# A softplus without the pass for the absolute value, in a gated layer followed by a mixture of experts

## The diff under test

Before, softplus(z) was max(z, 0) + ln(1 + exp(-|z|)): an absolute value from z in PSUM (two halves), an exponential over sp, a logarithm over sp, and a merge on VectorE. Now it is max(min(ln(1 + exp(z)), 44), z): the read of z makes the exponential, the logarithm follows, and the merge takes the minimum and the maximum. The pass over 128 x 1024 values between the two (L480) is left out, and ScalarE's own counter has three marks in a slot and not four.

```diff
+LN_TOP = 44.0
...
-                    def absolute(half):
+                    def exponential(half):
                         eng.wait_ge(z_done, 2 * g + half + 1)
                         if half == 0:
                             need(eng, x2_done, g)
                         cols = slice(2 * half, 2 * half + 2)
-                        return nc.scalar.activation(sp[:, cols], z_view[:, cols, 0:D], ACT.Abs)
+                        return nc.scalar.activation(sp[:, cols], z_view[:, cols, 0:D], ACT.Exp)
...
-                        absolute(0)
+                        exponential(0)
...
-                        own.mark(absolute(1))
+                        own.mark(exponential(1))
                         nc.scalar.activation(cc[:], z_view[:, :, D + N:NZ], ACT.Copy).then_inc(c_copied, 1)
                     if second:
                         norm_x2(1)
                     if first:
                         own.wait()
-                        own.mark(nc.scalar.activation(sp[:], sp[:], ACT.Exp, scale=-1.0))
-                        own.wait()
                         nc.scalar.activation(sp[:], sp[:], ACT.Ln, bias=1.0).then_inc(soft, 1)
...
-                run_slots(eng, slot, own, 4, setup)
+                run_slots(eng, slot, own, 3, setup)
...
                         eng.wait_ge(soft, g + 1)
-                        V.scalar_tensor_tensor(sp[:], z_view[:, :, 0:D], 0.0, sp[:], ALU.max, ALU.add)\
+                        V.scalar_tensor_tensor(sp[:], sp[:], LN_TOP, z_view[:, :, 0:D], ALU.min, ALU.max)\
                             .then_inc(z_free, 1)
```

## The program it belongs to

```python
delta = jax.nn.softplus(x @ W1.T + b1)
Bm = x @ W2.T + b2
Cm = x @ W3.T + b3
dB = jnp.einsum('bld,bln->bldn', delta, Bm)
h = x[..., None] * dB
y = jnp.einsum('bln,bldn->bld', Cm, h)          # y = x * delta * sum_n(Bm * Cm)
...
x = x + attn(layernorm(x))
x = x + ffn(layernorm(x))     # router over 8 experts, top 2; silu(gate) * up, then down, F = 512
```

## Baseline

| | |
|---|---|
| time, median of 2 runs | 1070.68 us (1069.19 to 1072.18) |
| span of the profiled execution | 1069.8 us |
| busy over the span | PE 947.9, DVE 483.1, ACT 459.0, POOL 409.6 us |
| busy in 120 to 200 us (80 us, first stage) | PE 68.15, DVE 61.53, ACT 49.66, POOL 45.25 us |
| busy in 370 to 1069.8 us (699.8 us, second stage) | PE 671.92, DVE 238.68, ACT 259.75, POOL 235.55 us |

### Its profile

One profiled execution on the slowest core, in us unless ns is written; L12 is line 12 of the kernel. 1 busy time (PEld: TensorE's weight loads), 2 busy tenths in 40 slices (PEclk: granted clock), 3 DMA queues, 4 the chain that ended last, 5 costly groups with the idle time before them and its releaser, 6 DMA issues.

```text
span 1069.8 us, 22092 instructions
## 1 busy us (share of the span) xinstructions
PE 947.9 (89%) x5142; PEld 800.8 (75%) x5143; DVE 483.1 (45%) x1498; ACT 459.0 (43%) x945; POOL 409.6 (38%) x446
## 2 busy tenths in 40 slices
PE   4788979889852799999999999999999999999995
PEld 3677767677742688888888888888888888887884
DVE  3668777777865233333333333333333333333331
ACT  4466565755633233333333333333333333333332
POOL 0136546555566033333333333333333333333333
PEclk9999998555565799999999999999999999999998
DMA  3235444444227133333333333333333333333332
GB/s 100 89 110 186 145 137 172 137 177 145 76 106 239 35 52 50 50 53 53 54 50 50 50 55 53 52 50 50 50 52 53 54 51 50 50 50 53 51 53 28
DMA packets 55461, 84.79 MB, mean 79 GB/s; under 512 B 7681, under 2 KB 43522, under 8 KB 55170
## 3 DMA queue, kind: packets, MB, share of 16 engines
q0 software_dynamic: 25584, 35.08, 19.1%
q1 hardware_dynamic: 29842, 49.35, 15.1%
HBM read 39.59 MB, written 44.80 MB: 79 GB/s over the span
## 4 chain that ended last, share of the span: by engine, by line
PE 59%; DMA 4%; issue 3%; ACT 0%; SPq 0%; POOL 0%; ACTq 0%; POOLq 0%; DVE 0%
PE z L1026 14%; PE z L1028 11%; PE z L1027 11%; PE bank L1044 6%; PE bank L1043 5%; PE bank L1045 5%; PE bank L1034 5%; DMA out<-y,idw 3%; PE bank L1010 3%; DMA xg<-sorted_rows 1%; ACT y L969 0%; SPq L911 0%; ACTq L964 0%; POOL out L931 0%; ACT ht L961 0%
## 5 line engine op out<-in xcount | busy, mean ns | idle before, releaser
L931 POOL DMA_INDIRECT out<-y,idw x135 | 210.3, 1558 | 149.2 <-ACT y L969 118.0
L1026 PE MATMUL z<-gate_up_hi,xg_t 128*128 x540 | 225.7, 418 | 13.5 <-issue 9.2
L992 DVE TENSOR_TENSOR h<-h,z 128x512 f32<-128x512 f32 x135 | 92.8, 687 | 318.6 <-ACT h L957 313.6
L1028 PE MATMUL z<-gate_up_hi,xg_t 128*128 x540 | 212.7, 394 | 0.0
L1027 PE MATMUL z<-gate_up_lo,xg_t 128*128 x540 | 211.8, 392 | 0.0
L957 ACT ACTIVATE h<-z 128x512 f32<-128x512 f32 x135 | 80.8, 598 | 293.3 <-PE bank L1034 290.4
L362 POOL DMA_INDIRECT sorted_rows<-rows,pos x128 | 130.2, 1017 | 102.6 <-DVE pos L703 68.5
L1043 PE MATMUL bank<-down_hi,ht 128*128 x540 | 163.0, 302 | 2.0 <-ACT y L969 1.8
L921 POOL COPY idw<-xg 128x9 int32<-128x9 int32 x135 | 26.0, 193 | 333.6 <-DMA out<-y,idw 322.6
L1044 PE MATMUL bank<-down_lo,ht 128*128 x540 | 152.2, 282 | 0.0
L1045 PE MATMUL bank<-down_hi,ht 128*128 x540 | 152.0, 281 | 0.0
(11 more groups left out here) (137 smaller groups left out, 1359.6 us busy)
## 6 DMA issues: line engine op xcount, KB each, us to landing
xg<-sorted_rows SPq DMA_DIRECT2D x135, 132.5 KB, 2.1
x<-x_in SPq DMA_DIRECT2D x16, 512.0 KB, 3.9
out<-x SPq DMA_DIRECT2D x16, 512.0 KB, 2.7
gate_up_raw<-gate_up_in SPq DMA_DIRECT2D x12, 512.0 KB, 5.0
down_raw<-down_in SPq DMA_DIRECT2D x12, 256.0 KB, 5.5
out<-y,idw POOLq DMA_INDIRECT x135, 3.8
sorted_rows<-rows,pos POOLq DMA_INDIRECT x128
gate_up_raw<-gate_up_in SPq DMA_DIRECT2D x2, 1024.0 KB, 5.8
```

The costliest lines, as they stand in the source:

```text
L931: eng.indirect_dma_start(out, bass.IndirectOffsetOnAxis(idw[:, (u - 2) % 4, 0:1].bitcast(u32), 0), y[:, u % 2], None, compute_op=ALU.add). ...
L992: V.tensor_tensor(h[:], h[:], gates[u % 2][1], ALU.mult).then_inc(h_done, 1)
L1026: T.matmul(bank, xg_t[:, u % 2, 0, c], hi[:, w], start=c == 0, stop=False)
L1028: last = T.matmul(bank, xg_t[:, u % 2, 1, c], hi[:, w], start=False, stop=c == DC - 1)
```

## Timing with the edit

Run time went down by 1.1%.

| | before | after |
|---|---|---|
| time, median of 2 runs | 1070.68 us (1069.19 to 1072.18) | 1058.51 us (1056.60 to 1060.42) |
| ratio to before, 95% interval | | 0.9888 (0.9854 to 0.9923) |
| span of the profiled execution | 1069.8 us | 1058.4 us |
| first tile of the second stage reaches TensorE at | 352.61 us | 339.89 us |
| from there to the end | 717.2 us | 718.5 us |

The kernel is 12.2 us (1.1%) faster. In the profiled executions 12.7 us went ahead of the second stage, nearly all of it between the products of the first and the sixteenth round, and the second stage took 1.3 us more. A round is the time from the start of one group's products on TensorE to the start of the next group's. The page of the kernel after gives the busy times and, in 40 slices, the granted clock; ScalarE is busy for 443.4 us and not 459.0, 16 instructions and 15.6 us less.

The account below looks back on a forecast made before the run. The first stage was taken as a ring of waits with no engine full, the second stage as unchanged; 0.65 us over 15 full rounds, 9.8 us, plus a little at the first gave 10 us off: 1060.5 us, range 1055.5 to 1066.5.

Parts of the forecast that it names:

- the one that was named: First stage: the removed ScalarE pass lies on the ring of waits; at most 1.05 us off each of 16 rounds, 16.8 us.
- What the pass is worth: ScalarE in each first-stage round: the removed exponential priced at 1.05 us; its replacement rides on the read of z.
- What VectorE allows: VectorE's subtraction for xt_lo ends at 239.81, products start at 240.45: some 0.64 us before VectorE itself holds the products.
- rival bound, VectorE: VectorE's xt_lo path to the products limits the gain to some 0.64 us per round; no separate chance given.
- The other bound that was named: GpSimd's scatters hold ScalarE for 1.31 us; that ring over two rounds allows about 0.7 us per round.
- The sum: First stage: 0.65 us over 15 full rounds, 9.8 us, and a little at the first: 10 us.
- The strongest way to the other side: Scatter waits and VectorE take over at once, transfers meet another phase, nothing comes off: 1072 us; no separate chance given.
- The link that was named: ScalarE copies xt only after exponential and logarithm; TensorE sits idle 2.27 us for that copy before the router products.

## Looking back

### Why the prediction was right, and where its terms were off

**The time.** 1060.5 us were forecast with a range of 1055.5 to 1066.5; measured were 1058.51. The main cause is the one that was named: the removed pass of 1.05 us stood, in each of 16 rounds, between the read of z and what TensorE and VectorE wait for. With a pass of that size put back just ahead of the logarithm the kernel took 1067.22 us; with the same pass in a gap of ScalarE it took 1061.05 us; the kernel before took 1069.63 us beside them. ScalarE's amount of work is thus not the cost, its place is. Where the wait for the copy of xt held the round before, the length fell from 18.77 to 17.77 us.

**What the pass is worth.** The prediction took 1.05 us. A logarithm that reads what the exponential writes started 1.08 us after it; one that follows an unrelated pass of the same size started after 0.95 us. The Trainium skill, "ScalarE: Activation LUTs", section "Step-by-step: what each stage is for", has the same cost per element for every function; this trace agrees, with 1.05 us for the exponential and 1.06 us for the logarithm over 1024 elements. The exponential on the read of z costs what the absolute value did there: each half takes 0.57 to 0.60 us, before and after.

**What VectorE allows.** This term was mis-sized. The prediction read from "no idle time before it" at the subtraction for xt_lo that VectorE had only the 0.64 us until TensorE took up the products, and put 0.65 us on a round. In fact the common round went from 18.77 to 17.77 us, by 1.00 us. VectorE had been held in two places without a wait marked in the profile: the merge, which waits for the logarithm, started 0.27 us after the start of the instruction before it, and the subtraction, which waits for ScalarE's xt_hi, 1.55 us after the start of the statistics. With the logarithm left out these are 0.13 and 1.32 us, VectorE's own order alone. That is 0.37 us more, and 0.64 + 0.37 = 1.01 us.

**Where it stops.** The prediction had the right rival bound, VectorE, but set it too near. The floor is 17.77 us: TensorE's products and ranks, then 8.3 us of VectorE without a gap. Without the logarithm as well the kernel took 1057.57 us, with the same round of 17.76 us, so the change took 1.00 of its 1.08 us in a common round, and a shorter logarithm finds nothing left there. The other bound that was named, the scatters of GpSimd with 0.7 us per round by an estimate, does not hold the common round: without the logarithm ScalarE still waited 1.12 us for them in one, and yet it was xt_lo that TensorE waited for at the products. It does hold single rounds of the changed kernel. In rounds 9 and 13 ScalarE waited 1.33 and 1.60 us for them, reached the second half of z 0.4 and 0.6 us after it was ready, and the rounds took 18.03 and 18.29 us, no less than before (17.93 and 18.06).

**Which rounds.** The sum took 15 equal rounds. They were not equal. In the two rounds in which the program's loop branches back, VectorE stood for 2.99 and 2.74 us before and 3.86 and 3.22 us after in front of the statistics with no wait that the profile shows, and the two rounds together took 41.87 us before and 42.24 after: no gain. The Trainium skill, "Runtime: NRT & Kernel Launch", section "Instruction fetch mechanics", says that a taken branch can force a fetch of instructions before execution goes on; the place of these gaps fits that, but no run here separates it from another cause. Why the gap grew is open, but in the profiles of all six kernels it ends at nearly the same point, 18.8 to 19.4 us after the start of that round's products, though VectorE comes to it anywhere from 15.0 to 16.5 us: who comes earlier waits longer.

The clock parts the others. TensorE's stretch from the copy of xt to the next products took 5.31 us in the common round before, so that it, and not VectorE, held the products. In four of the 15 rounds a part of it ran nearly twice as fast; these took 17.50 to 18.24 us before, and the change gained 0.48, -0.10, -0.23 and -0.18 us there. Behind the third round, a gain of about 1.00 us stands in four rounds only (the fifth, sixth, eighth and fourteenth). Against that, the first three rounds gained 6.7 us together (54.55 to 47.83), more than three passes; 2.0 us of it is the third round's products, which took 6.97 us up to the ranks behind them and not 8.97, because TensorE did part of them with starts 0.13 us apart and not 0.24. The twelfth round gained 2.08 us, with its products 1.0 us shorter in the same way. So 0.65 us times 15 came near the total because rounds of 1.00 us, rounds of nothing and rounds at another clock averaged to 0.83 us: that the sum came out so well is in part luck. Whether the change brings on the faster clock or chance does is not shown. The second stage gave 1.3 us back, within what single runs of a kernel differ by (1056.60 to 1060.42 us).

**The strongest way to the other side** was that VectorE and the scatters take over at once and nothing comes off. VectorE did take over, but only after 1.00 us in the common round; the scatters did so at once in two of the 15.

**The link that was named.** The prediction told the gain by the copy of xt, for which TensorE sat idle 2.27 us. That wait is real but it is one of two strands. With the copy put ahead of both passes in the kernel before, the wait fell to 0.48 us, and the kernel took 1068.68 us against 1069.63: VectorE's merge, which waited 0.56 us for the logarithm, and xt_lo behind it then held the products. Shortening that wait by 1.8 us was worth 0.36 us in the common round.

### What to carry to other kernels

The longest wait in a ring of engines tells where one strand passes, not what its removal is worth: look for the second strand out of the same instruction, and prefer the edit that shortens both. The slack of an engine is its distance to the next one plus its small pauses, which show only in the distance of its starts compared with a place where it runs freely. In a short loop, price the round with the branch back by itself; what a faster engine gains there may only be waited out. And look at which clock each round ran before pricing all of them by one: here a pass cost about 1 us where TensorE's stretch behind it ran slow, and next to nothing where it ran fast.

### What the runs showed of the hardware

- Two passes over 1024 elements on ScalarE start 0.95 us apart when the second doesn't read the first, and 1.08 us when it waits for it, though each lasts 1.05 us: the ends overlap.
- At the two branches back of its loop VectorE stood idle for 2.51 to 4.21 us in the profiles of the six kernels, and each time until 18.8 to 19.4 us after the start of that round's products.
- The granted clock of a stretch didn't always fit the matmuls in it. In the profile of the kernel before it is given as 1.00 for all of the first 176 us, and so for 45 to 60 us (the last row below: after the window and its length come busy time and count of each of five engines, then the clock, 1.00), yet the products there start 0.24 us apart, as they do at 229 to 231 us, in a stretch with 0.50, that is 1.2 GHz:

```profile
50.76 0.44 PE L822 MATMUL z<-wz,xt_hi 128*128 128x288 f32 x1
51.00 0.44 PE L823 MATMUL z<-wz,xt_lo 128*128 128x288 f32 x1
51.24 0.44 PE L821 MATMUL z<-wz,xt_hi 128*128 128x288 f32 x1
```

```profile
45.00:60.00 15.00, 15.00 (x64) 12.76 (x65) 10.82 (x59) 6.69 (x18) 2.50 (x2) 1.00 0.24 93
```

  The Trainium skill, "TensorE: Matmul & The Clock Gate", section "Seeing it yourself", warns that the recorded clock events can be unreliable; by that sentence the trace agrees. The lower mean clock after the change (0.868 against 0.921) is therefore no sign that TensorE was slower: in 23 further executions of the kernel before the mean lies between 0.851 and 0.875.
